# Layer one of a two-layer transformer: all couples of key blocks added by GpSimd, heads finished by GpSimd, a new order of work

**Trace summary.** The page is one execution under the profiler, slowest core; times in us unless marked ns, Lnnn a source line. Parts: engine busy times, 40 slices in busy tenths (PEclk is TensorE's granted clock), DMA queues, the critical chain, the costliest instruction groups (busy, mean ns, idle before and its releaser), DMA issues. The chain is left out here.

```text
span 2364.9 us, 42316 instructions
## 1 busy us (share of the span) xinstructions
PE 2278.5 (96%) x14832; PEld 1290.0 (55%) x14832; DVE 1623.7 (69%) x3693; ACT 1221.8 (52%) x2454; POOL 718.3 (30%) x607
## 2 busy tenths in 40 slices
PE   6899999999999999899999999987999999999989
PEld 5673333333333333478888888866644444444477
DVE  2246999999999998374444444362488888889567
ACT  3116777777777777442221212243166667676644
POOL 4004665655656656430000000002012121212152
PEclk9998999999999999899999999998899999999999
DMA  5654322223222200110000000003622312220011
GB/s 197 152 144 56 82 28 29 28 39 46 28 28 29 29 2 2 67 44 29 27 27 27 27 27 27 0 1 102 148 32 43 42 31 34 43 43 3 2 45 54
DMA packets 58905, 109.01 MB, mean 46 GB/s; under 512 B 11932, under 2 KB 23196, under 8 KB 58712
## 3 DMA queue, kind: packets, MB, share of 16 engines
q1 hardware_dynamic: 57864, 103.39, 21.2%
q0 software_dynamic: 848, 3.15, 0.4%
HBM read 73.75 MB, written 31.46 MB: 44 GB/s over the span
## 5 line engine op out<-in xcount | busy, mean ns | idle before, releaser
L792 DVE TENSOR_REDUCE l_maxima<-l_p_ring 128x1 f32<-128x512 f32 x1280 | 814.0, 685 | 69.5 <-PE l_p_ring L535 60.1
L730 ACT ACTIVATE l_w_hi_prob<-l_p_work 128x512 f32<-128x512 f32 (+3 forms) x1280 | 600.1, 535 | 270.4 <-PE l_p_work L557 264.8
L535 PE MATMUL l_p_ring<-xT_all 48*128 48x512 f32 (+3 forms) x1680 | 478.1, 417 | 0.0
L557 PE MATMUL l_p_work<-xT_all 50*128 50x512 f32 (+3 forms) x1680 | 453.4, 410 | 0.0
L499 POOL TENSOR_TENSOR l_part<-l_w_hi_prob,l_w_hi_prob 128x1024 f32<-128x1024 f32 x128 | 303.6, 2382 | 396.2 <-ACT l_w_hi_prob L730 387.2
L535 PEld LDWEIGHTS l_p_ring<-xT_all 48*128 48x128 f32 x1680 | 232.0, 185 | 274.0 <-DVE l_maxima L792 145.5
L730 ACT ACTIVATE x_prob<-l_p_work 128x512 f32<-128x512 f32 x512 | 278.4, 600 | 96.0 <-PE l_p_work L557 92.1
L557 PEld LDWEIGHTS l_p_work<-xT_all 50*128 50x128 f32 x1680 | 222.7, 185 | 184.6 <-ACT l_w_hi_prob L730 111.1
L577 PE MATMUL l_p_work<-l_w_hi_prob,v_all 128*32 128x512 f32 (+3 forms) x1536 | 301.2, 497 | 0.3 <-ACT l_w_hi_sums L690 0.2
L577 PE MATMUL l_p_work<-l_w_hi_prob,l_ones 128*32 128x512 f32 (+3 forms) x1536 | 301.2, 497 | 0.0
L789 DVE CUSTOM_DVE_ANT_0 l_masked_scores<-l_p_ring,l_mask 128x128 bf16<-128x128 f32 (+3 forms) x512 | 235.8, 487 | 47.2 <-PE l_p_ring L535 41.7
(11 more groups left out here) (169 smaller groups left out, 3731.6 us busy)
## 6 DMA issues: line engine op xcount, KB each, us to landing
xT_all<-q_parts SPq DMA_DIRECT2D x180, 128.0 KB
q_parts<-l_part SPq DMA_DIRECT2D x64, 256.0 KB
xT_all<-k_parts SPq DMA_DIRECT2D x90, 128.0 KB
k_parts<-l_part SPq DMA_DIRECT2D x40, 256.0 KB
xT_all<-k_parts SPq DMA_DIRECT2D x90, 64.0 KB
x<-in_x_T SPq DMA_DIRECT2D x4, 1024.0 KB, 11.2
ffn_w<-in_L_ffn_gate_w_T SPq DMA_DIRECT2D x8, 512.0 KB, 3.7
ffn_w<-in_L_ffn_up_w_T SPq DMA_DIRECT2D x8, 512.0 KB, 4.7
```

The lines of the kernel that those rows point to most:

```text
L535: filling = pe.matmul(p_ring[:, L.bank_at["maxima", n, u, sub] % L.ring, 0:keys], q[i][rows, n % 2, qt * P:(qt + 1) * P], k[i][rows, L.k_h ...
L557: pe.matmul(p_score[:, at % SCORE_BANKS, off:CH], k[i][rows, L.k_head(n), kt * P:(kt + 1) * P], q[i][rows, n % 2, qc * CH + off:(qc + 1) * ...
L730: act.activation(prob[step % L.prob_ring][:, sub, off:CH], p_score[:, at % SCORE_BANKS, off:CH], ACT.Exp, scale=HD ** -0.5).then_inc(exped, 1)
L792: dve.tensor_reduce(to, scores, AX.X, ALU.max).then_inc(freed, 1)
```

**Starting point.**

| | before |
|---|---|
| median of 3 runs | 2376.38 us (2368.53 to 2377.05) |
| profiled execution, its time and its span | 2366.85 us, span 2364.9 us |
| PE busy | 2278.5 us (96%) |
| DVE busy | 1623.7 us (69%) |
| ACT busy | 1221.8 us (52%) |
| POOL busy | 718.3 us (30%) |
| granted TensorE clock, mean | 0.98 |

**Task.**

```python
def _L0_attn_ref(x, wq, wk, wv, wo, lambda_q1, lambda_k1, lambda_q2, lambda_k2, subln_w):
    def _attn(q, k, v):
        scale = HEAD_DIM ** (-0.5)                       # HEAD_DIM = 16
        scores = jnp.einsum('bthd,bshd->bhts', q, k) * scale
        probs = jax.nn.softmax(scores, axis=-1)
        return jnp.einsum('bhts,bshe->bthe', probs, v)
    q = (x @ wq.T).reshape(b, t, NUM_HEADS, 2, HEAD_DIM)  # b = 2, t = 1024, NUM_HEADS = 16
    k = (x @ wk.T).reshape(b, t, NUM_HEADS, 2, HEAD_DIM)
    v = (x @ wv.T).reshape(b, t, NUM_HEADS, 2 * HEAD_DIM)
    ...
    attn = attn1 - lambda_full * attn2
    rms = jax.lax.rsqrt(jnp.mean(attn * attn, axis=-1, keepdims=True) + EPS)
    attn = attn * rms * subln_w * (1.0 - LAMBDA_INIT)
    return attn.reshape(b, t, NUM_HEADS * 2 * HEAD_DIM) @ wo.T

x = _layernorm(x + _L0_attn_ref(x, ...))
x = _layernorm(x + _L0_ffn_ref(x, ...))
x = _layernorm(x + _L1_attn_ref(x, ...))
x = _layernorm(x + _L1_ffn_ref(x, ...))
```

**Modification.** GpSimd adds the fourth couple of key blocks too (`PAIRED` 3 to 4), so that a head has four rounds of ones instead of five. A finished head's values, once turned, are copied by ScalarE out of the bank (`copy_turned`), which frees both banks. VectorE takes the reciprocals only (`invert`). GpSimd multiplies half of them by the negative lambda, multiplies the copy by them, and adds the two softmaxes (`finish`). Layer one's string of the order is new, the rounds of ones start one place earlier (`ONES_BEHIND`), and ScalarE's copies are placed anew (6, 12 and 26 exponentials after a head's last). Banks are freed by two counters now, and TensorE waits for the bank of each of a pair's products by itself, not for the later one.

```diff
@@ -71,10 +71,10 @@
 WORK_BANKS = 4
 PAIR_RING = 4
 JOINT_PRING = 8
-PAIRED = 3
+PAIRED = 4
 ONES_ROUNDS = PAIRED + KT - 2 * PAIRED
 SUM_LAG = 2
-ONES_BEHIND = 2
+ONES_BEHIND = 1
...
@@ -102,7 +102,7 @@
             self.steps = [(qc, kt, max(0, kt - QPC * qc) * P)
                           for qc in range(QC) for kt in range(QPC * (qc + 1))]
         self.rounds = KT if self.joint else len(self.steps)
-        self.outputs = 1 if self.joint else QC
...
@@ -127,6 +127,14 @@
                 fills += 1
                 self.bank_at[item], self.filled_at[item] = bank, fills
                 bank += 1
+        self.user = [x for x, _ in sorted(self.bank_at.items(), key=lambda x: x[1])]
+        reduced = 0
+        for item in self.user:
+            if item[0] == "turn" and self.joint:
+                self.freed_at[item] = 2 * (item[1] + 1)
+            else:
+                reduced += 1
+                self.freed_at[item] = reduced
...
@@ -219,8 +227,8 @@
         return n % 2 if self.k_heads == 2 else 0
 
 
-L0 = Layer("l0", D, D, False, "QDRUQUURDQURUQWRUQURWUQURQUDRQUUURWUQRUUQWXUURUDQUURWUQRQUUWTWRUUUQRWUQRUDQURUU",
-           24, (3, 11))
+L0 = Layer("l0", D, D, False, "QRUWUQURUQDRUUUQRWUQUURQDRUUQRUWQUURUQWRUUQDXTWRUUUQRDQUURQUWRUUQURWQUURQUWRUU",
+           24, (6, 12, 26))
...
@@ -486,6 +495,20 @@
                 pool.wait_ge(split_lo, len(jobs))
                 for step in range(3 * KD):
                     prepare_wo(step)
+            def finish(n):
+
+                pool.wait_ge(out_recip, n + 1)
+                pool.tensor_scalar(recip[:, :, 2:4, :], recip[:, :, 2:4, :], neg_lambda, None, ALU.mult).then_inc(out_kept, 1)
+                pool.wait_ge(turn_copied, 2 * (n + 1))
+                pool.wait_ge(out_kept, L.outputs * n + 1)
+                pool.tensor_tensor(half[:, :, :, :].rearrange("p j b w -> p b j w"), half[:, :, :, :].rearrange("p j b w -> p b j w"),
+                                   recip[:, :, :, :].to_broadcast([P, QPC, 4, VD]), ALU.mult).then_inc(out_kept, 1)
+                pool.wait_ge(out_kept, L.outputs * n + 2)
+                tile = (n // NH) * KT
+                to = attn[:, :].rearrange("p (t c) -> p t c", c=D)[:, tile:tile + KT, (n % NH) * VD:(n % NH + 1) * VD]
+                pool.tensor_tensor(to, half[:, 0:2, :, :].rearrange("p q b w -> p (q b) w"),
+                                   half[:, 2:4, :, :].rearrange("p q b w -> p (q b) w"), ALU.add).then_inc(out_kept, 1)
+
@@ -503,6 +526,9 @@
                 for s in range(S):
                     if L.joint and L.steps[s][1] % 2 and L.steps[s][1] < 2 * PAIRED:
                         add_pair(n, s)
+                    for m in range(max(n - 1, 0), n + 1):
+                        if L.joint and (2 * (m * S + S - 1) + 1 + L.copied_after[2]) // 2 == n * S + s:
+                            finish(m)
...
+            if L.joint:
+                finish(HEADS - 1)
...
         @block.tensor
         def _(pe):
             def take_bank(item):
 
-                if L.bank_at[item] >= L.ring:
-                    pe.wait_ge(freed, L.bank_at[item] - L.ring + 1)
+                if L.bank_at[item] < L.ring:
+                    return
+                older = L.user[L.bank_at[item] - L.ring]
+                if older[0] == "turn" and L.joint:
+                    pe.wait_ge(turn_copied, L.freed_at[older])
+                else:
+                    pe.wait_ge(freed, L.freed_at[older])
 
@@ -530,7 +563,7 @@
                 if u == 0:
                     pe.wait_ge(q_in[i], pair_loaded(n // 2))
                 for sub in subs:
-                    take_bank(("maxima", n, u, max(subs)))
+                    take_bank(("maxima", n, u, sub))
                     rows = slice(HALF * sub, HALF * sub + SROWS)
                     filling = pe.matmul(p_ring[:, L.bank_at["maxima", n, u, sub] % L.ring, 0:keys],
...
@@ -711,6 +744,13 @@
                 act.activation(squares[:, :, :], tiles[:, rows, (n % NH) * VD:(n % NH + 1) * VD], ACT.Square
                                ).then_inc(squared, 1)
 
+            def copy_turned(n):
+                act.wait_ge(out_recip, n + 1)
+                if n:
+                    act.wait_ge(out_kept, L.outputs * n)
+                turned = p_ring[:, L.bank_at["turn", n, 0] % L.ring, :].rearrange("p (b s w) -> p b s w", b=QPC, s=4)
+                act.activation(half[:, :, :, :].rearrange("p j b w -> p b j w"), turned, ACT.Copy).then_inc(turn_copied, 2)
+
@@ -752,7 +792,7 @@
             behind = 1 if L.causal else 2
             copies = {}
             for n in range(HEADS):
-                for qc, s in enumerate(L.qc_last if not L.joint else (S - 1, S - 1)):
+                for qc, s in enumerate(L.qc_last if not L.joint else (S - 1,) * 3):
...
@@ -762,8 +802,10 @@
                         copy_out(n, which)
                     elif which == 0:
                         copy_values(n)
+                    elif which == 1:
+                        copy_ones(n)
                     else:
-                        copy_ones(n)
+                        copy_turned(n)
                 if at % (2 * S) == (S // 2 if L.joint else S) and at >= 2 * S * behind:
                     square(at // (2 * S) - behind)
...
@@ -830,24 +872,13 @@
                     out=to, in0=half[:, :, 1, :], scalar=neg_lambda, in1=half[:, :, 0, :],
                     op0=ALU.mult, op1=ALU.add).then_inc(out_kept, 1)
 
-            def keep_joint(n):
-
-                values, ones_at = (p_ring[:, L.bank_at["turn", n, i] % L.ring, :].rearrange("p (b s w) -> p b s w", b=QPC, s=4)
-                                   for i in range(2))
+            def invert(n):
+
+                sums_of_ones = p_ring[:, L.bank_at["turn", n, 1] % L.ring, :].rearrange("p (b s w) -> p b s w", b=QPC, s=4)
                 dve.wait_ge(filled, L.filled_at["turn", n, 1])
                 if n:
-                    dve.wait_ge(out_kept, n)
-                dve.reciprocal(recip[:, :, :, 0], ones_at[:, :, :, 0]).then_inc(out_recip, 1)
-                dve.wait_ge(out_recip, n + 1)
-
-                dve.tensor_tensor(half[:, :, :, :].rearrange("p j b w -> p b j w"), values, recip[:, :, :, :].to_broadcast([P, QPC, 4, VD]),
-                                  ALU.mult).then_inc(freed, 2)
-                dve.wait_ge(freed, L.bank_at["turn", n, 1] + 1)
-                tile = (n // NH) * KT
-                to = attn[:, :].rearrange("p (t c) -> p t c", c=D)[:, tile:tile + KT, (n % NH) * VD:(n % NH + 1) * VD]
-                dve.scalar_tensor_tensor(
-                    out=to, in0=half[:, 2:4, :, :].rearrange("p q b w -> p (q b) w"), scalar=neg_lambda,
-                    in1=half[:, 0:2, :, :].rearrange("p q b w -> p (q b) w"), op0=ALU.mult, op1=ALU.add).then_inc(out_kept, 1)
+                    dve.wait_ge(out_kept, L.outputs * n - 1)
+                dve.reciprocal(recip[:, :, :, 0], sums_of_ones[:, :, :, 0]).then_inc(out_recip, 1)
 
             def average(n):
                 rows = slice((n // NH) * KT, (n // NH + 1) * KT)
@@ -882,7 +913,7 @@
                         average(at[0] - 3)
                 elif what == "turn" and L.joint:
                     if at[1]:
-                        keep_joint(at[0])
+                        invert(at[0])
                 elif what == "turn":
                     keep(*at)
                     if at[1] == QC - 1 and at[0]:
```

More of the change, by code:

```diff
@@ L104, in __init__ @@
         self.rounds = KT if self.joint else len(self.steps)
-        self.outputs = 1 if self.joint else QC
+        self.outputs = 3 if self.joint else QC
         self.pairs = []
@@ L117, in __init__ @@
         self.shift_store = later[1] if len(later) > 1 else None
-        self.filled_at, self.bank_at = {}, {}
+        self.filled_at, self.bank_at, self.freed_at = {}, {}, {}
         bank = fills = 0
@@ L331, in attention_phase @@
             paired, ones_summed, ones_copied = sem("paired"), sem("ones_summed"), sem("ones_copied")
+            turn_copied = sem("turn_copied")
         loaded, squared, averaged, wo_ready = sem("loaded"), sem("squared"), sem("averaged"), sem("wo_ready")
@@ L787, in reduce @@
                         if before:
-                            dve.wait_ge(freed, L.bank_at["maxima", before[0], before[1], sub] + 1)
+                            dve.wait_ge(freed, L.freed_at["maxima", before[0], before[1], sub])
                         dve.tensor_tensor_reduce(masked_scores[sub][:, 0:keys], scores, mask[:, CH - keys:CH], 1.0, MASKED,
@@ L794, in make_shift @@
             def make_shift(n):
-                dve.wait_ge(freed, max(L.bank_at["maxima", n, U - 1, sub] for sub in range(2)) + 1)
+                dve.wait_ge(freed, max(L.freed_at["maxima", n, U - 1, sub] for sub in range(2)))
                 if n:
@@ L824, in keep @@
                                   ALU.mult).then_inc(freed, 1)
-                dve.wait_ge(freed, bank + 1)
+                dve.wait_ge(freed, L.freed_at["turn", n, qc])
```

**After the run.** The kernel now needs 1.2% less time.

The changed kernel takes 2345.07 us (median, 2343.07 to 2347.0) against 2375.14 us before (median of four runs, one more than the table of before has); the ratio is 0.9877 with a 95% interval of 0.9862 to 0.9892, so it is faster by 1.2%, 30.1 us.

The account below looks back on a forecast made before the run. TensorE, VectorE close behind, was taken to set the pace, 24.6 us a head. About 1 us a head over 32 heads, less 6 us for GpSimd and 2 us for the end, left 26 to 28 us: 2349 us, range 2330 to 2372.

Parts of the forecast that it names:

- A head would lose about 1 us, its two limits falling by about as much.: Layer one's attention: TensorE loses 34 us over 32 heads, VectorE 38 us, so about 1 us a head.
- The round lies on the path only if VectorE gets shorter too, by 1.18 us of finishing.: Layer one's heads: TensorE's 1.07 us round counts only as VectorE also loses its 692 ns multiplication and 485 ns combination.
- GpSimd would hold some heads, 6 us, and the end would be 2 us longer.: Layer one's attention: couple buffers and output weights delay some heads, 6 us off the gain; last head's end, 2 us.
- The strongest way to slower, a chain on GpSimd of more than a head.: GpSimd's additions, finishing and buffers delay TensorE's rounds: head about 25.2 us, some 2395 us; slower by over 0.5%, chance 0.11.
- the 21.2 us of the sum: GpSimd's work in a head: eight additions, 19.1 us, plus product, half-sized sum and scaling, about 21.2 us of 23.6 us.

**Why the prediction was right, and where its reasons were wrong.**

The main cause is the round of ones that GpSimd's fourth couple takes off TensorE, together with the new order of work; in no run did one of them gain without the other, and moving the finishing off VectorE adds about a tenth of the gain. Adding the fourth couple alone, in the old order, left the time where it was (ratio 1.0032, 1.0017 to 1.0047; 24.62 us a head). The new order and the moved finishing with five rounds left it there too (1.0013, 1.0 to 1.0026; 24.79 us a head). Both together, with the finishing still on VectorE, gave nearly all of it: 2347.89 us, 0.9889 (0.9872 to 0.9906), 23.57 us a head. With the finishing moved as well it is 2345.07 us, 0.9877, 23.45 us a head. Five rounds in two other, even orders, with the finishing on VectorE, took 2483.07 and 2424.66 us.

VectorE's time in one head, from a turn to the next, in us, shows what became shorter:

| | head | busy | not busy |
|---|---|---|---|
| before | 24.61 | 22.54 | 2.07 |
| fourth couple alone, old order | 24.64 | 22.44 | 2.20 |
| fourth couple and new order, finishing on VectorE | 23.55 | 22.41 | 1.14 |
| the whole change | 23.45 | 21.43 | 2.02 |

In the first three VectorE has nearly the same work. What the round and the order together take away, 1.06 us a head, is almost all time in which VectorE stood still, most of it waiting for TensorE. Moving the finishing then takes 0.98 us of work from it, and 0.88 us of that come back as time in which it stands still.

The forecast was 2349 us, within 2330 to 2372 us. That it came so near is partly luck: it took the gain to be a round's length because VectorE would get shorter by as much, which was not needed, and it gave nothing to the new order, which was. Step by step:

- *A head would lose about 1 us, its two limits falling by about as much.* The size held: 24.61 to 23.45 us, 1.16 us. One round of ones is 1.07 us.
- *The round lies on the path only if VectorE gets shorter too, by 1.18 us of finishing.* This step failed: with the finishing given back to VectorE the kernel still took 2347.89 us. VectorE's share was read as a second limit, 91% of the head, and its work was subtracted. But VectorE pauses once a head anyway, at the turn, when TensorE turns and sums and fills no bank; in the new order the pause is 1.11 us when the finishing is gone, and with the finishing given back the two operations, 0.69 and 0.48 us, fill it. Work that falls into a pause that another engine makes costs almost nothing here (0.12 us a head), however busy its engine looks.
- *The new order was given no term.* This was the missing step. In the old order the removed round stood where VectorE is the slower one: two rounds of ones stand 3.9 us apart there, whether or not the removed one stands between them, since six maxima lie between and VectorE needs about 0.65 us for each. With the round gone TensorE waits for VectorE there, and the other places, where VectorE waits, stay as they were. The new order puts six products, three pairs, between most rounds. A round and three pairs take TensorE 1.90 us where VectorE doesn't hold it (measured with the maxima cut to half of the keys), and VectorE's three maxima of 0.65 us take it 1.95 us, so that the two match: VectorE reduces 29 maxima in a row, 18.87 us.
- *GpSimd would hold some heads, 6 us, and the end would be 2 us longer.* The sum, 8 us, was near what the ends cost, 3.7 and 5.6 us; the places were not those forecast. Heads in the middle lose nothing to GpSimd, also those in which it prepares the output weights: with half of its additions left out they took the same 23.45 us. The second head takes 27.15 us, 3.7 us more than the rest, since GpSimd issues five transfers for 3.9 us in it, its additions come late and TensorE waits 2.27 us for them. And the last heads, from the turn of head 29 to the next stage, take 40.7 instead of 35.1 us. With half of the additions left out the second head takes 23.63 us and the last heads 37.5 us, so GpSimd costs 3.5 and 3.2 us there; the rest of the longer end was not taken apart. The time of that run, 2333.05 us, is 12 us lower, but in the profiled pair only 5.0 us of the difference lie in the attention; the rest lies behind it, where nothing was changed.
- *The strongest way to slower, a chain on GpSimd of more than a head.* It did not come: the prices were right in sum, 8 times 2.38 and 2.1 us, 21.1 us against the 21.2 us of the sum, and the head is 23.45 us. Something like it came under the old order: the whole change took 2515.29 us there, and in the head looked at ScalarE waited 2.24 us for GpSimd's finishing and TensorE 1.20 us behind it. A head is some 6 us longer in that run than before, and rounds at a lower clock are part of that, so how near the forecast's chain was isn't shown.

What holds the changed kernel now: with the maxima cut to half of the keys a head takes 22.97 us, so VectorE still costs it 0.5 us; what holds the 22.97 us was not pulled apart, and TensorE's round and three pairs, 1.90 us apart in that run, are the likeliest. Whether an order with five rounds could have gained something is open; three were tried and none did, and each lost time to more than the fifth round. Whether the finishing's move would gain in the old order is open too, as the one run with both was slowed by waits of its own (2515.29 us).

**What to carry to other kernels.**

Work taken off an engine counted here only at places where others wait for that engine: before pricing it, look at what stands on both sides of it in the timeline and ask whether the distance shrinks when it is gone. When two engines hand each other small buffers, match them group by group (here one round and three pairs against three maxima), and look for the pauses that remain: they are room for work that looks expensive by its engine's share. GpSimd, at 93%, cost time only at the ends of the stage and where it had an odd job, not in the steady part.

**What was not expected of the hardware.**

After TensorE had stood still for 7.5 us at the start of the heads (it waited for the row of shifts), its granted clock was 0.51 of full speed from 212 to 218 us, the lower of its two levels (1.2 GHz), and a round took 1.93 us instead of 1.06 us:

```profile
212.22 0.80 PE L590 MATMUL l_p_work<-x_early_q,x_early_k 50*128 50x512 f32 x2 [7.49 <-DMA x_early_q<-l_shift_rows]
...
213.77 1.93 PE L626 MATMUL l_p_work<-x_prob,v_all 128*32 128x512 f32 x8
```

Busy us of PE, PEld, DVE, ACT, POOL, then the granted clock, DMA share and GB/s, in three stretches of the changed kernel:

```profile
204.00:212.00 8.00, 0.73 (x5) 0.18 (x1) 1.46 (x3) 0.49 (x2) 4.30 (x2) 0.73 0.59 72
212.00:218.00 6.00, 5.78 (x23) 2.09 (x27) 2.82 (x5) 3.08 (x6) 0.00 (x0) 0.51 0.00 0
218.00:226.00 8.00, 8.00 (x64) 3.15 (x56) 7.08 (x12) 6.88 (x15) 5.76 (x3) 1.00 0.00 0
```

In the run of the whole change under the old order TensorE's waits were far shorter, 1.20 us in the head shown, and rounds of 1.93 us stand among rounds of 1.06 us there; the granted clock from 700 to 800 us was 0.84, a mean over both levels. How much of that kernel's 5.8% is the clock was not taken apart.

Products of 48 and 50 rows that lie in opposite halves of the partitions run together: in the run with five products between rounds, 2483.07 us, a maximum's and a score's begin at 704.02 and 704.03 us. An odd one takes a pair's place: five of them and a round take 1.90 us, as six and a round do, while four and a round took 1.67 us (705.14 to 706.81 us in the run with four or six between rounds). The Trainium skill, "TensorE: Matmul & The Clock Gate", Part 3: Packing small matmuls — row/col tiling, states of small matmuls in tiles of the array that they overlap when their row groups don't conflict. The trace agrees for the two halves, with products that begin 0.01 us apart. What an odd product costs in the whole of a kernel is not shown, as that run has other waits too.
